# Edge preparation and pair sums moved between the steps of the table loop, zero transfers paced on GpSimd's queue, loops written out

## The diff under test

What it does, part by part:

1. `loads` are issued last: weights, x, then edges. VectorE's zeroing of `hd` comes first of all.
2. The table loop carries the preparation. Steps 0 to 6 have an edge group each after their copies, step 7 computes cells and keys, and from step 9 (QSTEP) on each step has two quads: one compared before and one after the projections. Saves of edge groups follow the table's saves on SP.
3. PSUM banks are shared out anew for this: one bank for the transposed x and one for q, k, v, instead of two each by parity.
4. 61 zero blocks go out from GpSimd's queue: seven when the edges are in, the others each when the table has done 4/5 of a step more. Their source is `hd`, 14 KB of zeros per partition. The other 30 go out from ScalarE's queue, two in each of the first 15 batches, in two pieces of 7 KB per partition.
5. `a_tab` is laid out so that a partition's part of a block is 14 KB in one piece, for zeroing and for reading (`a_flat`, `a_chunks`); the cell arithmetic follows that.
6. Scatters start at batch 17 instead of 18.
7. `y_rows` uses four banks instead of two. All hardware loops are written out, the last two (L1509, L1514) too.

```diff
-ZG = 5
+QSTEP = 9
+SB = 17
 ZB = 2
-SB = 18
-def steps_by_pairs(eng, first, last, step, tail=0):
+def each_step(first, last, step):
+
+    for n in range(first, last):
+        step(n, n // 2, n % 2, n < 2)
...
+        def key_quads(n):
+            q = 2 * (n - QSTEP)
+            return (q, q + 1) if 0 <= q < QUADS else ()
...
+            for n in range(NT):
+                save(n, n // 2, n % 2, n < 2)
+                if 1 <= n <= EG:
+                    save_edges(n - 1)
...
+            pool.wait_ge(zero_set, 1)
+            pool.wait_ge(edges_in, 16 * len(loads))
+            for b in range(ZT):
+                if b > 6:
+                    pool.wait_ge(kv_copied, 4 * (b - 6) // 5)
+                G.dma_start(a_flat[b, :, :], hd[:, 0:KB * 512]).then_inc(a_zeroed, 16)
             pool.wait_ge(tabs_complete, 1)
...
             def sum_keys(q):
                 pe.wait_ge(eq_ready, q + 1)
+                if q >= 2:
+                    pe.wait_ge(tot_added, q - 1)
+                else:
+                    pe.wait_ge(cell_ready, 1)
                 for s in range(GRP):
+                    last = M.matmul(bank[1 + 2 * (q % 2)][:, s:s + 1], eq[:, q % 2, s, :], ew_c[:, GRP * q + s:GRP * q + s + 1],
+                                    start=True, stop=True)
...
+            def table(n, par):
+                qs = key_quads(n)
+                if n + 2 < NT:
+                    turn(n + 2, par)
+                if key_quads(n - 1):
+                    sum_keys(key_quads(n - 1)[1])
+                if qs:
+                    turn_keys(qs[0])
+                if n + 1 < NT:
+                    project(n + 1, 1 - par)
+                if qs:
+                    sum_keys(qs[0])
+                    turn_keys(qs[1])
                 relate(n, par)
+                if 1 <= n <= EG:
+                    turn_edges(n - 1)
...
+            def add_totals(q):
+
+                dve.wait_ge(tot_done, q + 1)
+                V.tensor_copy(tot[:, GRP * q:GRP * (q + 1)], bank[1 + 2 * (q % 2)][:, 0:GRP]).then_inc(tot_added, 1)
...
+            def table(n, par):
+                qs = key_quads(n)
+                if n + 2 < NT:
+                    mask_x(n + 2, par)
+                if qs:
+                    match_keys(qs[0])
+                    if qs[0]:
+                        add_totals(qs[0] - 1)
+                    match_keys(qs[1])
+                    add_totals(qs[0])
+                copy_tab(n, n // 2, par)
+                if n < EG:
+                    edge_group(n)
+                if n == EG:
+                    cells()
```

More of the change, by code:

```diff
@@ L24 @@
 LEAD = 40
-ZG = 5
+PACE = 5
+QSTEP = 9
+SB = 17
 ZB = 2
-SB = 18
-PACE = 5
-def steps_by_pairs(eng, first, last, step, tail=0):
[L33 to L39, removed]
+def each_step(first, last, step):
+    for n in range(first, last):
+        step(n, n // 2, n % 2, n < 2)
 class Links:
@@ L358, in save @@
             def save(n, i, par, peeled):
-                rows = NR if (isinstance(n, int) and n == NF) else P
+                rows = NR if (n == NF) else P
                 sp.wait_ge(k_copied, n + 1)
@@ L513, in _, with edge_columns @@
             al = Links(act, act_link)
[L514 to L522, removed]
+            def edge_columns(g):
                 n = min(P, ET - g * P)
@@ L622, in attend @@
                 al.at((TPB + NG) * (b - 1) + NG + 2)
-                first = ZG * EG + (NT - 3) // 2 + ZB * (b - 1)
-                zero_blocks(first, max(first, min(NBLK, first + ZB)))
-                if not (isinstance(b, int) and b == NB - 1):
+                for z in range(ZT + ZB * (b - 1), min(NBLK, ZT + ZB * b)):
+                    act.dma_start(a_flat[z, :, :].rearrange("p (a f) -> p a f", a=2),
+                                  zero.rearrange("p (a f) -> p a f", a=1).to_broadcast([P, 2, KB * 256]))\
+                       .then_inc(a_rest_zeroed, 16)
+                if not (b == NB - 1):
                     indices(b + 1, 1 - par, False, 64 * (i + par))
@@ L1013, in _ @@
             V.memset(f9[:, :], 1.0).then_inc(pads_set, 1)
[L1014 removed]
+            V.memset(hd[:, :], 0.0).then_inc(zero_set, 1)
             def match_keys(q):
@@ L1058, in _ @@
-            dve.wait_ge(base_turned, -(-T1 // P))
-            own, base_, col, lo_f = scr[:, 1, :], bank[7][:, 0:T1], scr[:, 2, :], scr[:, 3, :]
-            col_i, lo_i = scr[:, 1, :].bitcast(I32), scr[:, 4, :].bitcast(I32)
-            for k0 in range(0, T1, P):
-                w = min(P, T1 - k0)
-                dl.inc(V.scalar_tensor_tensor(out=own[:, k0:k0 + w], in0=iota_j[:, 0:w], scalar=float(NP_ + k0),
-                                              in1=base_[:, k0:k0 + w], op0=ALU.add, op1=ALU.subtract))
@@ L1322, in _ @@
             counts["links"] = prep_links + dl.n
-            steps_by_pairs(dve, 1, NB, step, tail=2)
+            each_step(1, NB, step)
             f = weigh_batch(NB - 1, 1, None)
```

298 lines of the change are left out of this document (145 added, 153 removed).

## The computation

```
k, q, v = x @ Wk[type], x @ Wq[type], x @ Wv[type]             # 4 node types
a[e] = (rel_att[etype] k[src]) . q[dst] * rel_pri / 4          # 6 edge types, 8 heads
attn = softmax over the edges of one dst
h[dst] += attn * (rel_msg[etype] v[src]);  x1 = LN(x + LN(x + gate*(h @ Wa[type]) + (1-gate)*x))
for l in 1..3:  h = BN(A @ (h @ W_l) + b_l), relu for l < 3     # A[dst, src]: normalized edge weights
out = LN(x1 + h)
```

## The kernel as it stood

| | |
|---|---|
| median of 3 runs | 4673.92 us (4673.48 to 4674.56) |
| profiled execution, its own time | 4670.77 us |
| its span, first to last instruction | 4669.0 us |
| TensorE busy in the span | 3624.8 us (78%) |
| VectorE / ScalarE / GpSimd busy | 51% / 19% / 56% |
| moved by DMA | 1032.91 MB, mean 221 GB/s |
| granted TensorE clock, mean | 0.857 |

### One profiled run, no edit

The page is one execution under the profiler, slowest core; times in us unless marked ns, Lnnn a source line. Parts: engine busy times, 40 slices in busy tenths (PEclk is TensorE's granted clock), DMA queues, the critical chain, the costliest instruction groups (busy, mean ns, idle before and its releaser), DMA issues. The chain is left out here.

```text
span 4669.0 us, 60889 instructions
## 1 busy us (share of the span) xinstructions
PE 3624.8 (78%) x16302; PEld 2505.6 (54%) x16302; DVE 2398.7 (51%) x7679; ACT 900.6 (19%) x2048; POOL 2606.1 (56%) x2705
## 2 busy tenths in 40 slices
PE   3978856666666666665349999969999988999991
PEld 2976646666556655653035555545555545555551
DVE  1343226666666666665245544454544445554445
ACT  0002225455545555550120000000000000000001
POOL 0000025555777777777717777746677764767771
PEclk9999976677766766676579999989999989999995
DMA  9736667777544454440049888958889877888871
GB/s 315 278 132 261 266 228 267 265 260 248 146 137 135 141 145 135 137 115 1 13 139 305 291 296 297 301 178 294 294 290 301 298 232 243 299 287 300 300 244 37
DMA packets 642232, 1032.91 MB, mean 221 GB/s; under 512 B 77908, under 2 KB 269065, under 8 KB 642035
## 3 DMA queue, kind: packets, MB, share of 16 engines
q1 hardware_dynamic: 459714, 653.61, 42.1%
q0 software_dynamic: 99328, 210.05, 15.1%
q10 hardware_dynamic: 82992, 166.99, 9.8%
HBM read 801.72 MB, written 228.66 MB: 221 GB/s over the span
## 5 line engine op out<-in xcount | busy, mean ns | idle before, releaser
L506 POOL DMA_INDIRECT stage<-h_tab,earr x1536 | 1456.8, 948 | 774.2 <-issue 361.4
L975 PE MATMUL bank<-arena,xr 128*128 128x512 f32 (+1 forms) x3822 | 1694.0, 590 | 9.5 <-DVE xr L1419 9.5
L483 POOL DMA_INDIRECT arena<-kv_tab,idxr x832 | 810.0, 974 | 1089.8 <-ACT idxr L578 664.5
L975 PEld LDWEIGHTS bank<-arena,xr 128*128 128x128 f32 x3822 | 697.9, 191 | 723.2 <-issue 713.1
L1459 DVE TENSOR_TENSOR sums<-sums,bank 128x128 f32 x1536 | 434.1, 283 | 780.9 <-PE bank L947 775.4
L1430 DVE TENSOR_SCALAR oh<-iota_j,earr 128x128 f32<-128x128 f32 x1536 | 587.1, 384 | 87.4 <-DVE sums L1450 43.9
L947 PEld LDWEIGHTS bank<-oh,stage 128*128 128x128 f32 x3072 | 409.2, 197 | 237.6 <-issue 191.5
L947 PE MATMUL bank<-oh,stage 128*128 128x128 f32 x3072 | 422.0, 282 | 52.7 <-DMA stage<-h_tab,earr 42.1
L816 PE MATMUL bank<-arena 128*128 128x128 f32 x1664 | 267.5, 319 | 245.1 <-DVE arena L1154 201.3
L651 ACT ACTIVATE rs<-mv,epsc 128x49 f32<-128x49 f32 (+1 forms) x6 | 1.9, 316 | 2263.1 <-DVE mv L1493 2016.8
L830 PE MATMUL bank<-oh,stage 128*128 128x128 f32 x1664 | 316.7, 352 | 92.2 <-DVE sums L1249 90.0
(11 more groups left out here) (206 smaller groups left out, 3186.7 us busy)
## 6 DMA issues: line engine op xcount, KB each, us to landing
arena<-a_tab SPq DMA_DIRECT2D x252, 1792.0 KB
a_tab<-nodes ACTq DMA_DIRECT2D x91, 1792.0 KB
arena<-q_tab SPq DMA_DIRECT2D x832, 64.0 KB
kv_tab<-stage SPq DMA_DIRECT2D x48, 768.0 KB, 7.2
arena<-a_tab SPq DMA_DIRECT2D x21, 1568.0 KB
arena<-rel_d SPq DMA_DIRECT2D x52, 512.0 KB, 5.3
stage<-h_tab,earr POOLq DMA_INDIRECT x1536
arena<-kv_tab,idxr POOLq DMA_INDIRECT x832, 2.8
```

Of the source, the lines that this page charges most:

```text
L483: G.indirect_dma_start(kv[:, par, t, :], None, kv_tab, bass.IndirectOffsetOnAxis(idxr[:, par, t:t + 1], 0))\
L506: G.indirect_dma_start(gring[:, (q % NG) * GRP + s, :], None, h_tab[l], bass.IndirectOffsetOnAxis(src_i[:, t:t + 1], 0)).then_inc(row_land ...
L975: mm = M.matmul(o_[:, 0:cw], xr[:, n, :], abuf[B % NBUF][:, n % KB, 0:cw], start=n == 0, stop=n == NT - 1)
```

## Measured

Run time went down by 1.7%.

The changed kernel takes 4591.04 us (median of 8 runs, 4582.09 to 4597.18); the kernel before, 4670.93 (8 runs, 4665.03 to 4674.56). The ratio is 0.9827, 95% interval 0.9817 to 0.9838: faster by 1.7%, where 2.8% was forecast. 4591 lies in the range but 51 us above the predicted 4540, and 10 us from the rival "saves held up" (4601). The profiled execution has a span of 4590.4 us, 78.6 less than before.

What follows compares the result with a forecast made beforehand. It took the kernel as a chain of hardly overlapping stages, each with its own limit (TensorE in GCN). Sum: 4669 - 109 (table) + 5 (attention) - 5 (scatters) - 25 (last loops) = 4535, adjusted to 4540 us; range 4485 to 4615.

Steps and rivals of the forecast that it cites:

- saves held up: Rival, chance 0.20: in the table loop kv and q saves land late in most steps; steps of 10.5 us, 4601 us.
- Table start, 42 us, and edge loads in near 57: Table starts near 42 us; VectorE waits for edge loads until near 57 us, costing 7 us.
- Steps 0 to 8: First table steps: 8.8 us with an edge group, 14 with cell arithmetic, then 7; step 9 starts at 131 us.
- The stall of the backlog: Steps 0 to 8: zero blocks and saves exceed what the DMA can drain; 20 us taken, bounds 0 and 51.
- Steps 9 to 48: Table steps with two quads each: 9.5 us a step, 380 us for 40, plus 10 us for late saves.
- The single bank: Table loop: one bank for xT and for q, k, v costs nothing as long as ScalarE copies within a step.
- signs of being wrong: Quad loads at 0.22 us, ScalarE waiting over 8 us a step with TensorE behind, or edge loads much after 57 us.
- the DMA share of the loop: Expected sign in the table loop: a DMA share of 0.8 or more.
- The clock: Rival, chance 0.08: quads pull the table loop to the lower clock level; 17.6 us a step, 4904 us.
- Attention: Attention batches: 5 us more for longer zero pieces in 15 batches; otherwise 0, bounds -15 to 0.
- Scatters, node part, GCN: After attention: four fewer tail scatters, -5.1 us; four banks and written-out node loop worth nothing; GCN 0, bounds -10 to 0.
- The last loops: Last two loops written out: 23.5 down to 11 us and 25.8 down to 13, together -25 us.

Runs made afterwards that it cites:

- late: The changed kernel with all 61 zero transfers of the table held back until 9 tables are copied, then 1.6 per step; 4554.9 us, ratio 0.9754.
- q_first: The changed kernel with each table step's q save issued ahead of its kv save and of the wait for its three copies; 4540.95 us, ratio 0.9724.
- small: The changed kernel with the table's zero transfers at the same pace but in 2048-byte pieces instead of 14336-byte ones; 4544.3 us, ratio 0.9733.
- late_q_2k: The changed kernel with table zero transfers held back until 9 tables are copied, q save first, and attention zero pieces of 2048 bytes; 4494.1 us, ratio 0.9619.
- before_out: The kernel before, with only the loops that run in pairs of steps (table saves, attention) written out; 4665.98 us, ratio 0.9998.
- before_ends: The kernel before, with only its two last loops over the 49 node tiles written out; 4642.85 us, ratio 0.9945.

## Review

### Why the prediction was right in part

*Table start, 42 us, and edge loads in near 57.* Right to some 2 us. TensorE's first transposes start at 43.1, and the first edge group starts at 59.4. Step 0 takes longer than taken (its kv save goes out at 57.5), so the wait for the edge loads is 2.9 us, where 7 was allowed.

*Steps 0 to 8: 131 us at the start of step 9.* Too low by 13: without any zero transfer (late) the ninth kv save is issued at 143.9. From save to save, steps with an edge group took 8.5 to 10.4 us there (the first 11.7) for the 8.8 predicted, the step with the cell arithmetic 16.5 for 14. The waits for the mask have the predicted size. What the sum lacks is that the projections behind them run in part at the lower clock level. At the pace of q_first's loop the projections of 58 to 144 us would take 24.1 us and not the 32.7 that TensorE spent on them: an estimate of 9 of the 13 us, from the busy times of L774 and L771 in late and of the same products in q_first.

*The stall of the backlog: "The bounds are 0 and 51 us; I take 20".* **This term failed.** It measured 60 us (203.5 against 143.9), above my upper bound. I counted bytes and thought that "part of the backlog can be carried on". It can't: the save of an edge group holds VectorE, the mask is behind it, and hardly any work overlaps (8 of 41 us) while the blocks go out at 415 GB/s. The bound itself was wrong since it let the nine steps' work run beside the drain at full rate. In 58 to 204 us 47 MB moved, so nearly all of the 48 counted was drained before step 9, and at a mean of 322 GB/s, not 381, as the engines were half idle in between (a share of 0.53 in 113 to 129 us). My own rows had the mechanism: VectorE's 31.1 us wait for an edge save, which I gave to a rival only.

*Steps 9 to 48: 9.5 us each and 10 us of late saves, 390 in all.* 403.6. Two errors: the step itself is 8.9 to 9.0 us where no save is late (q_first, small), so the quads cost 2.2 us on top of 6.7, less than the 2.8 taken; and the late q save costs 47 us (403.6 less 356.7 in q_first), not 10. Half of these 47 are TensorE's waits, the other half its slower work behind them, a term that the prediction doesn't have at all. I wrote that q's save "may take 11" us to land. It took 8.9, and TensorE stood in every second step all the same: ScalarE's copy must also be over before TensorE wants the one bank, so the cover was shorter than a step. The single bank "costs nothing as long as ScalarE copies within a step" named the condition, and it didn't hold. ScalarE's 8.6 us of waiting a step with TensorE behind it is one of the prediction's own signs of being wrong, and the DMA share of the loop, 0.73, stayed under the 0.8 that it expects.

Together 13 + 39.5 + 13.6 = 66 us, by which the table's last saves are late (607.1 for 541). The rival "saves held up" is what happened, in both of its parts; its sizes were 31 us more at the start and 30 more in the loop, and the runs show 40 and 14 more (37 with the step as short as it is). That its 4601 lies 10 us from the measurement is in part luck: its start is too small, and its steps are too long by the quads that cost less.

*The clock.* Right for what it asks, whether the quads pull the loop down: weight loads of 0.97 us for eight refute that rival, and in q_first, where TensorE doesn't wait for a save, the loop's granted clock is 1.00. The rule of the Trainium skill's TensorE: Matmul & The Clock Gate, Part 4, on transposes did not carry over to this mixture. Incomplete for the rest: the lower level came in all the same, for the projections behind a wait, and cost about 9 us in steps 0 to 8 (estimated above) and 23 us in the 40 steps behind them. The 196 us for 80 quads in the preparation go with 2.45 us from compare to compare, so 0.20 us a load and not 0.22; the sum uses the former.

*Attention.* +4.3 and -6.4 against +5 and 0. The sum was inside its bounds, but the +5 had a wrong reason (late_q_2k), and the later batches gained about what before_out shows.

*Scatters, node part, GCN.* -5.2 for -5.1. The written-out node loop with its four banks ends earlier, but VectorE then waits 126 us for the operation behind the scatters, where it waited 57.3: worth nothing, as predicted. GCN unchanged.

*The last loops.* -28.7 for -25, shown alone by before_ends. The statistics took 9.6 us, not 11.

### What to carry to other kernels

A filler transfer that "fits" by bytes must be placed by what waits for a save: look for the engine that waits for a buffer to be free and for what stands behind it on that engine, and keep large blocks away from the stretch in which saves are on the path. Where TensorE would stand even for 1 or 2 us a step, look at its products behind the wait and not at the wait alone. Issue a small save as soon as its data are there, ahead of the large one; if it can't go first, shorten the pieces of what shares its engines. A bound made of bytes by rate holds only if the work really runs beside the drain.

### What the runs showed of the hardware that I had not expected

- Handing a transfer to its queue can itself take long: SyncE's issues took 12.26 and 24.35 us behind nine zero blocks, against 0.33 in the same loop later. Without the zero blocks (late) the same two kinds of issue take 0.66 to 0.74 and 0.33 in these steps. All later saves of that engine wait too.
- The same bytes in packets of 4.0 instead of 12.7 KB cost about 12% more of the engines' time per byte and made the 64 KB save of another queue land in 5.0 us instead of 8.9; the kernel gained 47 us.
- A wait of TensorE can cost about twice its length: in the 40 steps of the changed kernel it idled 24 us more than in q_first and took 23 us longer for the same instructions, at a mean granted clock of 0.95 instead of 1.00.
- The mean rate of a stretch can hide that its transfers come in bursts: 278 GB/s at a share of 0.76 were 20 us at 389 GB/s with full engines and 11 us at 68 GB/s. Beside the table's dense saves the loop reached 392 GB/s at 0.96.
